# Half projections between the passes of 32x32 block products, and block pairs issued alternately, on eight cores

## The chip, the cores and the metric

One Trainium2 chip, all 8 cores, each with its own 2 of the 16 batch entries (256 tokens of width 256). There is no exchange between cores. The metric is the device time of the slowest core in microseconds (us).

## The reference, cut to what matters

The program is one transformer block in float32: a 16-head causal attention, then a gated delta rule (this is the part that the change touches), then a gated adapter network and a quantised feed-forward network. The gated delta rule projects the tokens to 16 key heads (q and k) and 32 value heads (v) and to a gate z, runs a causal convolution of 4 taps and SiLU over q, k and v, and then solves, for each head and each chunk of 64 tokens, a unit triangular system:

```python
A = jnp.tril(-(k_beta @ jnp.swapaxes(k, -1, -2)) * decay, -1)
T = jax.scipy.linalg.solve_triangular(eye - A, jnp.broadcast_to(eye, A.shape), lower=True)
u = T @ v_beta
w = T @ (k_beta * jnp.exp(g)[..., None])
...
v_new = u_i - w_i @ state
out_i = q_i * jnp.exp(g_i)[..., None] @ state + attn @ v_new
```

The kernel takes a batch entry (128 tokens) as one triangular system of 128 rows, which gives the same outputs.

## The kernel before, in words

**Groups and steps.** The 16 key heads are handled in 8 groups (m = 0 to 7) of 2 key heads. A group has 8 units (2 key heads, 2 batch entries, 2 value heads each); a unit is one 128x128 triangular inverse. Groups 0 to 3 are step 0, groups 4 to 7 are step 1, since the inverse is built for 32 units at once.

**The inverse.** ScalarE copies the 32x32 diagonal blocks of Bm to diag_l (`diagonal`). VectorE transposes them to lanes (`to_lanes`, line 1338), GpSimd inverts them by forward substitution (`substitute`, lines 546 and 549), VectorE turns the result back (`from_lanes`, lines 1342 and 1343) and copies it to the diagonal of Ue (`spread`, line 1358). Then TensorE joins blocks. `first_of_32(f)` (stage ya) and `second_of_32(f)` (stage yb) make the off-diagonal 32x32 blocks for 16 units (f = 0, 1 in step 0 and 2, 3 in step 1); p = 0 and 1 are the two block pairs of a unit, on partitions 0 to 63 and 64 to 127. A ya product contracts over the low 32 partitions of its pair and writes the high 32; a yb step has two products, both contracting over the high 32, one writing the low 32 and one the high 32. ScalarE reads ya (`read_ya`, to Y1, which is lane_T), VectorE reads yb (`read_yb`, lines 1367 and 1368). `first_of_64` and `second_of_64` (yc, yd) do the same with 64x64 blocks. Each float32 product shows in the trace as two weight loads and two matmuls; nearly all of TensorE's products carry line 570, a helper's.

**Projections.** p (q and k), v and z are the projections of a group; each has two halves (for p and v the two tiles t, for z the two batch entries b), each half with a bank of its own. y (`project_out`) is the output projection of a group; its weights arrive through two slots of the tile wo. Some pieces of weights are split into two reduced-precision parts (`wsplit`, three products instead of one float32 product): v1, v2, z3, v4, z4, z6, z7 among them; z2 and p7 are not.

**What sets the order.** Every engine runs a list written out by hand (PE_ORDER, ACT_ORDER, DVE_ORDER, POOL_ORDER, and LOAD_ORDER for the queue of SyncE); within an engine nothing overtakes, and engines meet at semaphores. Banks of PSUM are two rings in order of use: `proj` with 3 banks (p, v, z, ea, t) and `work` with 4 (gk, vt, ya, yb, yc, yd, u, o). A stage waits until the use 3 (or 4) before it has been read. In LOAD_ORDER, `wo5` stands ahead of `small0` and `float0` (the loads of xr, agu_s, qg_s, qu_s), and `load_wo(5)` waits for the end of y3; `weight0` waits for yc7. On VectorE, quant0 to quant10 (lines 1408 to 1420; they need qg_s and qu_s) stand between `ryb3` and `gate4`.

## Time and profile before

| | us |
|---|---|
| median of 3 runs | 383.07 (382.31 to 384.77) |
| the profiled execution | 386.0 |
| its span, on core 6, the slowest | 384.2 |
| spans of the eight cores | 374.8 to 384.2 |
| TensorE matmul busy on core 6 | 329.8 (86%) |
| VectorE / ScalarE / GpSimd busy | 275.3 / 205.3 / 167.8 |

The profile is one execution, followed on core 6. Times count from the start of its span. "PE" is TensorE's matmul side, "PEld" its weight loads, "DVE" VectorE, "ACT" ScalarE, "POOL" GpSimd, "SPq" SyncE's queue of transfers. The granted clock is 1.00 at 2.4 GHz and 0.50 at 1.2 GHz. The start of ya0 in step 0 (140.95) and that of ya2 in step 1 (257.15) are called T0 below.

### The profile page before, as it was taken

The page shows a single profiled execution, that of the slowest core. Times are in us where ns is not written, and L with a number is a line of the kernel's source. Part 1 is how long each engine was busy: PE and PEld are TensorE (multiplying, and loading weights), DVE is VectorE, ACT ScalarE, POOL GpSimd, SP SyncE. Part 2 cuts the span into 40 slices and gives each one's busy share as a digit, 9 for nine tenths or more (in the row PEclk, how much of TensorE's full clock was granted, in tenths as well). Part 3 has the DMA queues.
Part 4 walks back from the last instruction along what each step waited for, and adds up shares of the span by engine and source line. Part 5 has one row for each costly group of instructions (what it writes and reads, how often), then busy time and mean ns, then how long its engine had stood idle before and what let it go on. Part 6 is the DMA issues. An engine that isn't in the chain of part 4 may idle for free. (4 is left out here: it accounts for less than half of the span.)

```text
span 384.2 us, 7052 instructions; the slowest of 8 cores (374.8 to 384.2 us)
## 1 busy us (share of the span) xinstructions
PE 329.8 (86%) x2670; PEld 279.3 (73%) x2670; DVE 275.3 (72%) x693; ACT 205.3 (53%) x533; POOL 167.8 (44%) x216
## 2 busy tenths in 40 slices
PE   5988875858679889999899988889999879499996
PEld 5766764634578559878788966669889778379996
DVE  1366778899986898588787799785792946925913
ACT  0471576639547643168783986651035769324524
POOL 3002085773688881192211688952000044503914
PEclk9899998899969995599999999995567999879999
DMA  7901031003321220004004011125000197000000
GB/s 133 333 23 56 3 109 55 0 1 109 126 95 49 84 90 2 4 0 165 0 1 165 1 57 55 56 76 202 2 2 1 54 342 302 2 0 3 0 3 27
DMA packets 8242, 26.78 MB, mean 70 GB/s; under 512 B 1680, under 2 KB 2320, under 8 KB 7696
## 3 DMA queue, kind: packets, MB, share of 16 engines
q1 hardware_dynamic: 8064, 26.06, 19.5%
q10 hardware_dynamic: 144, 0.26, 0.8%
q8 instruction: 21, 0.34, 0.4%
q14 instruction: 13, 0.11, 0.1%
HBM read 26.06 MB, written 0.26 MB: 69 GB/s over the span
## 5 line engine op out<-in xcount | busy, mean ns | idle before, releaser
L1276 DVE SCALAR_TENSOR_TENSOR cbuf<-bank,taps,cbuf 128x254 f32<-128x254 f32 (+2 forms) x192 | 75.9, 474 | 14.7 <-ACT cbuf L943 14.6
L570 PE MATMUL bank<-xT,wraw 128*128 128x256 f32 x192 | 46.0, 386 | 6.9 <-DVE cbuf L1276 6.8
L570 PEld LDWEIGHTS bank<-xT,wraw 128*128 128x128 f32 x192 | 35.0, 190 | 15.8 <-DVE cbuf L1276 7.5
L549 POOL TENSOR_TENSOR lane_T<-lane_T,lane_p 128x31 f32<-128x31 f32 (+15 forms) x62 | 36.5, 588 | 4.9
L546 POOL TENSOR_TENSOR lane_p<-diag_u,lane_T 128x31 f32<-128x31 f32 (+15 forms) x62 | 31.3, 505 | 10.8 <-DVE diag_u L1338 6.1
L943 ACT ACTIVATE cbuf<-bank,taps 128x256 f32<-128x256 f32 x64 | 26.0, 479 | 14.6 <-PE bank L570 14.6
L570 PE MATMUL bank<-goT,wo 128*128 128x256 f32 x128 | 30.8, 396 | 1.5 <-ACT goT L943 1.5
L570 PEld LDWEIGHTS bank<-goT,wo 128*128 128x128 f32 x128 | 24.9, 198 | 6.2 <-issue 2.7
L405 POOL TENSOR_TENSOR wg_l<-wg_s,wg_h 128x2048 fp32r<-128x2048 f32 x1 | 4.5, 4532 | 50.8 <-ACT wg_h L943 50.8
L505 POOL TENSOR_TENSOR V<-upto_t,g_hi 128x512 fp32r<-128x512 f32 x16 | 16.6, 1040 | 16.6 <-PE bank L570 16.6
L570 PE MATMUL bank<-kq 128*128 128x256 f32 x64 | 20.0, 454 | 4.1 <-DVE Bm L1304 4.1
L562 POOL TENSOR_TENSOR hl_<-hT,hh_ 128x256 fp32r<-128x256 f32 x8 | 13.4, 1702 | 18.3 <-ACT hh_ L943 18.3
L514 POOL TENSOR_SCALAR_AFFINE_SELECT att<-att 128x1024 f32<-128x1024 f32 x8 | 8.7, 1090 | 28.6 <-DVE Bm L1304 28.6
L392 POOL TENSOR_TENSOR wsplit<-wraw,wsplit 128x1024 fp32r<-128x1024 f32 x3 | 7.1, 2360 | 29.8 <-ACT wsplit L943 29.8
L943 ACT ACT_TABLE_LOAD x11 | 14.1, 1283 | 11.0 <-PE bank L570 10.8
L570 PE MATMUL bank<-w_tok,Ue 128*128 128x128 f32 x128 | 18.4, 303 | 1.9 <-DVE go L1392 1.3
L570 PEld LDWEIGHTS bank<-kq 128*128 128x128 f32 x64 | 13.7, 226 | 8.1 <-DVE Bm L1304 3.5
L570 PEld LDWEIGHTS bank<-w_tok,Ue 128*128 128x128 f32 x128 | 17.7, 216 | 2.6 <-DVE go L1392 1.5
L570 PE MATMUL bank<-up,att 128*128 128x128 f32 x128 | 16.3, 280 | 3.6 <-ACT up L943 2.0
L943 ACT ACTIVATE w_tok<-bank 128x128 f32<-128x128 f32 x64 | 16.9, 317 | 4.6 <-PE bank L570 4.5
L943 ACT ACTIVATE up<-bank,cpos 128x128 f32<-128x128 f32 x64 | 17.7, 416 | 2.4 <-PE bank L570 2.3
L570 PE MATMUL bank<-wraw,xT 128*128 128x512 f32 x32 | 15.3, 608 | 4.2 <-ACT E L943 1.9
(247 smaller groups left out, 915.8 us busy)
## 6 DMA issues: line engine op xcount, KB each, us to landing
...
wd_s<-in_wd SPq DMA_DIRECT2D x1, 1024.0 KB, 11.1
qg_s<-in_qg SPq DMA_DIRECT2D x1, 768.0 KB, 5.8
qu_s<-in_qu SPq DMA_DIRECT2D x1, 768.0 KB, 8.4
```

Of the source, the lines that this page charges most:

```text
L392: return eng.tensor_tensor(split_part(idx, 1), wraw[:, idx % RAW_SLOTS], split_part(idx, 0).bitcast(F32), ALU.subtract)
L405: eng.tensor_tensor(w_l[:], w[:], w_h[:].bitcast(F32), ALU.subtract).then_inc(m_ad_l[n], 1)
L505: i = pool.tensor_tensor(V[:, h, half], upto, g[:, KG * m + h].bitcast(F32).rearrange("p b (h i) -> p (b h) i", i=1).broadcast_to([P, 4, P ...
L514: pool.affine_select(out=seen, in_=seen, compare_op=ALU.is_ge, fill=0.0, base=0, pattern=[[0, UG], [1, P]], channel_multiplier=-1).then_in ...
L546: pool.tensor_tensor(prod, lane_A[:, j + 1:BK, j:j + 1].broadcast_to([P, h, w]), lane_T[:, j:j + 1, 0:w].broadcast_to([P, h, w]), ALU.mult ...
L549: pool.tensor_tensor(rows, rows, prod, ALU.add).then_inc(d_solve.sem, 1)
L562: pool.tensor_tensor(hl_[:, ct, :], hT[:, ct, :], hh_[:, ct, :].bitcast(F32), ALU.subtract).then_inc(m_hl, 1)
L570: return pe.matmul(out_, lhsT, rhs, start=start, stop=stop)
L943: return act.activation(out_, in_, fn, **kw)
L1276: i = dve.scalar_tensor_tensor(out=whole[:, h].rearrange("p (b t) -> p b t", b=NB)[:, :, back:S], in0=before[:, h].rearrange("p (b t) -> p ...
```

## The change

PE_ORDER knows eight new stage names for halves: pa/pb, va/vb, za/zb (a half of a projection) and wa/wb (a half of the output projection y). In step 0 z2, which stood ahead of ya0, and p7, which stood behind u0, are cut in halves: `ya0 za2 ya1 zb2 yb0 pa7 yb1 pb7 yc0`. In step 1 y3, which stood ahead of vt7, and z6, which stood behind yb3, are cut: `ya2 wa3 ya3 wb3 yb2 za6 yb3 zb6 yc4`. ScalarE's list has silu_z2 and tap_p7 moved accordingly (rya0, silu_v3, rya1, silu_z2, tap_p7), VectorE's has the two convolutions of p7 on either side of ryb1. `first_of_32` and `second_of_32` now run over n outside and p inside, so that products of the two block pairs alternate; both banks are waited for at the start and both are signalled at the end of the pass. The order of the pieces of weights does not change. Lines beginning with @@ are places in the file.

```diff
--- before.py
+++ after.py
@@ -43,16 +43,16 @@
 
 
 PE_ORDER = """
-p0 p1 p2 gk0 p3 ea0 gk1 ea1 ss0 gk2 ea2 ss1 gk3 ea3 z0 z1 p4 ss2 v0 ss3 v1 vt0 v2 ss4 vt1 p5 vt2 p6 v3 ss5 z2 ss6 ya0 ya1 yb0
-yb1 yc0 gk4 ea4 yd0 yc1 ea5 gk5 u0 p7 yc2 yc3 o0 ea6 yd1 z3 u1 gk6 t0 ss7 o1 gk7 ea7 y0 t1 yd2 yd3 y1 u2 vt3 v4 o2 u3 z4 v5
-o3 t2 vt4 v6 y2 t3 vt5 vt6 v7 z5 y3 vt7 ya2 ya3 yb2 yb3 z6 yc4 yc5 yd4 yd5 yc6 u4 u5 o4 z7 o5 yd6 yc7 t4 y4 u6 o6 t5 yd7 y5
+p0 p1 p2 gk0 p3 ea0 gk1 ea1 ss0 gk2 ea2 ss1 gk3 ea3 z0 z1 p4 ss2 v0 ss3 v1 vt0 v2 ss4 vt1 p5 vt2 p6 v3 ss5 ss6 ya0 za2 ya1
+zb2 yb0 pa7 yb1 pb7 yc0 gk4 ea4 yd0 yc1 ea5 gk5 u0 yc2 yc3 o0 ea6 yd1 z3 u1 gk6 t0 ss7 o1 gk7 ea7 y0 t1 yd2 yd3 y1 u2 vt3 v4 o2 u3 z4 v5
+o3 t2 vt4 v6 y2 t3 vt5 vt6 v7 z5 vt7 ya2 wa3 ya3 wb3 yb2 za6 yb3 zb6 yc4 yc5 yd4 yd5 yc6 u4 u5 o4 z7 o5 yd6 yc7 t4 y4 u6 o6 t5 yd7 y5
 u7 o7 t6 y6 t7 y7
 """
 
 ACT_ORDER = """
 hi0 tap_p0 beta0 tap_p1 silu_p0 sq0 silu_p1 sq1 tap_p2 silu_p2 tap_p3 dec0 silu_p3 sq2 dec1 diag0 sq3 dec2 diag1 dec3 diag2
 silu_z0 hi8 diag3 silu_z1 tap_p4 hi9 silu_p4 tap_v0 sq4 tap_v1 silu_v0 keep0 silu_v1 tap_v2 keep1 silu_v2 tap_p5 keep2 tap_p6
-silu_p5 hi15 sq5 tap_v3 silu_p6 sq6 hi16 silu_z2 rya0 rya1 silu_v3 ryc0 dec4 ryd0 ryc1 dec5 diag4 ru0 tap_p7 ryc2 diag5 so0
+silu_p5 hi15 sq5 tap_v3 silu_p6 sq6 hi16 rya0 silu_v3 rya1 silu_z2 tap_p7 ryc0 dec4 ryd0 ryc1 dec5 diag4 ru0 ryc2 diag5 so0
 dec6 ryd1 ryc3 silu_p7 silu_z3 sq7 ru1 hi17 rt0 so1 diag6 dec7 rt1 ryd2 ryd3 diag7 ru2 keep3 tap_v4 so2 ru3 silu_z4 silu_v4
 tap_v5 so3 hi22 keep4 silu_v5 rt2 tap_v6 hi23 silu_v6 keep5 rt3 tap_v7 keep6 silu_z5 silu_v7 keep7 rya2 rya3 silu_z6 ryc4
 ryc5 ryd4 ryd5 ryc6 ru4 so4 ru5 so5 ryc7 silu_z7 rt4 ryd6 adapt0 ru6 so6 rt5 ryd7 adapt1 adapt2 ru7 so7 rt6 adapt3 rt7
@@ -61,7 +61,7 @@
 DVE_ORDER = """
 conv_p0 conv_p1 beta0 conv_p2 conv_p3 conv_p4 conv_p5 conv_p6 conv_p7 mask0 fac0 maskb0 mask1 maskb1 mask2 maskb2 mask3
 maskb3 norm0 fac1 lanes0 conv_p8 conv_p9 lo9 fac2 conv_v0 conv_v1 conv_v2 conv_v3 fac3 conv_v4 conv_v5 fac4 conv_p10 conv_p11
-conv_p12 conv_p13 fac5 conv_v6 unlane0 spread0 conv_v7 fac6 ryb0 lo16 ryb1 mask4 maskb4 mask5 maskb5 conv_p14 conv_p15 gate0
+conv_p12 conv_p13 fac5 conv_v6 unlane0 spread0 conv_v7 fac6 ryb0 lo16 conv_p14 ryb1 conv_p15 mask4 maskb4 mask5 maskb5 gate0
 mask6 fac7 maskb6 gate1 lo17 mask7 norm1 maskb7 lanes1 conv_v8 conv_v9 gate2 conv_v10 conv_v11 gate3 conv_v12 conv_v13 lo22
 lo23 conv_v14 conv_v15 unlane1 spread1 ryb2 ryb3 quant0 quant1 quant2 quant3 quant4 quant5 quant6 quant7 quant8 quant9
 quant10 gate4 quant11 gate5 quant12 quant13 gate6 adlo1 gate7
@@ -87,7 +87,16 @@
 PE_STAGES = stages(PE_ORDER)
 
 
-PIECES = [stage for stage in PE_STAGES if stage[0] in ("p", "v", "z")]
+HALVES = {"pa": ("p", 0), "pb": ("p", 1), "va": ("v", 0), "vb": ("v", 1), "za": ("z", 0), "zb": ("z", 1), "wa": ("y", 0), "wb": ("y", 1)}
+
+
+def halves(kind):
+
+    whole, half = HALVES.get(kind, (kind, None))
+    return whole, (0, 1) if half is None else (half,)
+
+
+PIECES = [(halves(kind)[0], m) for kind, m in PE_STAGES if halves(kind)[0] in ("p", "v", "z") and 0 in halves(kind)[1]]
 PIECE = {piece: idx for idx, piece in enumerate(PIECES)}
 
 CONVS = {piece: n for n, piece in enumerate(x for x in PIECES if x[0] != "z")}
@@ -357,14 +366,15 @@
 
         proj_uses, work_uses = [], []
         readers = {"z": d_zg, "ea": d_E, "t": d_goT, "gk": d_B, "vt": d_w, "u": d_up, "o": d_go, "ya": d_ya_read, "yb": d_yb_read}
-        for kind, m in PE_STAGES:
+        for stage_, m in PE_STAGES:
+            kind, hs = halves(stage_)
             uses = proj_uses if kind in ("p", "v", "ea", "t", "z") else work_uses
             if kind in ("yc", "yd"):
                 uses += [((kind, m), {"yc": d_yc_read, "yd": d_yd_read}[kind], m + 1)]
             elif kind in ("p", "v"):
-                uses += [((kind, m, t), d_conv, conv_bank(kind, m, t) + 1) for t in range(2)]
+                uses += [((kind, m, t), d_conv, conv_bank(kind, m, t) + 1) for t in hs]
             elif kind in readers:
-                uses += [((kind, m, h), readers[kind], 2 * m + h + 1) for h in range(2)]
+                uses += [((kind, m, h), readers[kind], 2 * m + h + 1) for h in hs]
         proj, work = Banks(ps[0:3], proj_uses), Banks(ps[3:7], work_uses)
         z_ring = proj
         small, y_acc = ps[7], ps[7]
@@ -689,22 +699,24 @@
                         i = mm(bank, *((w_, x_) if weights_first else (x_, w_)), c == 0 and n == 0, c == DC - 1 and n == len(parts) - 1)
                 return i
 
-            def project_qkv(kind, m):
+            def project_qkv(kind, m, tiles_=(0, 1)):
 
                 idx = PIECE[kind, m]
-                piece_ready(pe, idx)
-                for t in range(2):
+                if 0 in tiles_:
+                    piece_ready(pe, idx)
+                for t in tiles_:
                     proj.wait_free(pe, (kind, m, t))
                     for h in range(KG):
                         col = (t * KG + h) * P
                         i = products_of(proj.bank((kind, m, t))[:, h * T:(h + 1) * T], idx, True, slice(col, col + P), slice(0, T))
                     i.then_inc(d_proj.sem, 1)
 
-            def project_z(m):
+            def project_z(m, batches=(0, 1)):
 
                 idx = PIECE["z", m]
-                piece_ready(pe, idx)
-                for b in range(NB):
+                if 0 in batches:
+                    piece_ready(pe, idx)
+                for b in batches:
                     z_ring.wait_free(pe, ("z", m, b))
                     products_of(z_ring.bank(("z", m, b))[:], idx, False, slice(0, COLS), slice(b * S, (b + 1) * S)).then_inc(d_proj.sem, 1)
 
@@ -752,29 +764,30 @@
 
 
             def first_of_32(f):
+                d_unlane.wait(pe, UNLANE * (f // 2 + 1))
                 for p in range(2):
-                    lo, hi, both = slice(64 * p, 64 * p + BK), slice(64 * p + BK, 64 * p + 2 * BK), slice(64 * p, 64 * p + 2 * BK)
-                    d_unlane.wait(pe, UNLANE * (f // 2 + 1))
                     work.wait_free(pe, ("ya", f, p))
-                    bank = work.bank(("ya", f, p))
-                    for n in range(16):
+                for n in range(16):
+                    for p in range(2):
+                        lo, hi, both = slice(64 * p, 64 * p + BK), slice(64 * p + BK, 64 * p + 2 * BK), slice(64 * p, 64 * p + 2 * BK)
                         u = 16 * (f % 2) + n
                         rows = both if n == 0 else hi
-                        i = mm(bank[rows, n * BK:(n + 1) * BK], Bm[lo, u, rows], diag_l[lo, u, :], True, True)
-                    i.then_inc(d_ya.sem, 1)
+                        i = mm(work.bank(("ya", f, p))[rows, n * BK:(n + 1) * BK], Bm[lo, u, rows], diag_l[lo, u, :], True, True)
+                i.then_inc(d_ya.sem, 2)
 
             def second_of_32(f):
+                d_ya_read.wait(pe, 2 * f + 2)
                 for p in range(2):
-                    lo, hi = slice(64 * p, 64 * p + BK), slice(64 * p + BK, 64 * p + 2 * BK)
-                    d_ya_read.wait(pe, 2 * f + p + 1)
                     work.wait_free(pe, ("yb", f, p))
-                    bank = work.bank(("yb", f, p))
-                    for n in range(16):
+                for n in range(16):
+                    for p in range(2):
+                        lo, hi = slice(64 * p, 64 * p + BK), slice(64 * p + BK, 64 * p + 2 * BK)
+                        bank = work.bank(("yb", f, p))
                         u = 16 * (f % 2) + n
                         rows, units = (slice(64 * p, 64 * p + 2 * BK), slice(u, u + 2)) if n == 0 else (lo, slice(u, u + 1))
                         mm(bank[rows, n * BK:(n + 1) * BK], Y1[hi, units, :].rearrange("p a b -> p (a b)"), diag_u[hi, u, :], True, True)
                         i = mm(bank[hi, n * BK:(n + 1) * BK], diag_u[hi, u, :], Y1[hi, u, :], True, True)
-                    i.then_inc(d_yb.sem, 1)
+                i.then_inc(d_yb.sem, 2)
 
 
             def first_of_64(m):
@@ -827,12 +840,13 @@
                         i = pe.transpose(proj.bank(("t", m, h))[:, n * P:(n + 1) * P], go[:, h, n, :], ident[:])
                     i.then_inc(d_gt.sem, 1)
 
-            def project_out(m):
-
-                pe.wait_ge(wo_in[m % WO_SLOTS], 16 * (m // WO_SLOTS + 1))
+            def project_out(m, hs=(0, 1)):
+
+                if 0 in hs:
+                    pe.wait_ge(wo_in[m % WO_SLOTS], 16 * (m // WO_SLOTS + 1))
                 if m == 0:
                     d_ss_read.wait(pe, GROUPS)
-                for h in range(2):
+                for h in hs:
                     d_goT.wait(pe, 2 * m + h + 1)
                     gated = goT[:, h].rearrange("p (b n) t -> p n b t", b=NB)
                     for hh in range(HH):
@@ -840,12 +854,17 @@
                             first = (m, h, hh, e) == (0, 0, 0, 0)
                             last = (m, h, hh, e) == (GROUPS - 1, 1, HH - 1, DC - 1)
                             i = mm(y_acc[:, e * T:(e + 1) * T], wo[:, m % WO_SLOTS, h * HH + hh, e * P:(e + 1) * P], gated[:, hh], first, last)
-                i.then_inc(d_y.sem, 1)
+                if 1 in hs:
+                    i.then_inc(d_y.sem, 1)
 
             stage = {"p": lambda m: project_qkv("p", m), "v": lambda m: project_qkv("v", m), "z": project_z,
                      "ss": sums_of_squares, "ea": log_decays, "gk": products, "vt": turn_v,
                      "ya": first_of_32, "yb": second_of_32, "yc": first_of_64, "yd": second_of_64,
-                     "u": inverse_times_v, "o": attention, "t": turn_outputs, "y": project_out}
+                     "u": inverse_times_v, "o": attention, "t": turn_outputs, "y": project_out,
+                     "pa": lambda m: project_qkv("p", m, (0,)), "pb": lambda m: project_qkv("p", m, (1,)),
+                     "va": lambda m: project_qkv("v", m, (0,)), "vb": lambda m: project_qkv("v", m, (1,)),
+                     "za": lambda m: project_z(m, (0,)), "zb": lambda m: project_z(m, (1,)),
+                     "wa": lambda m: project_out(m, (0,)), "wb": lambda m: project_out(m, (1,))}
             for kind, m in PE_STAGES:
                 if (kind, m) == ("yc", 0):
                     pe.wait_ge(zeroed, 2)
```

## Rows read from the trace of the kernel before

**Rows 1.** Chain of waits that ended last, core 6: start us, us, what

```profile
257.15 37.66 PE bank L570 x516
...
297.04 0.18 DVE nt L1376
...
303.37 6.80 DMA wg_s<-in_wg
```

**Rows 2.** TensorE in step 0: start us, us, engine, line, output and inputs, count, idle before

```profile
134.41 1.96 PE L570 MATMUL bank<-wraw,xT 128*128 128x512 f32 x4
...
138.94 0.95 PE L570 MATMUL bank<-ones,go 128*128 128x1 f32 x8
...
140.95 7.47 PE L570 MATMUL bank<-diag_l,Bm 32*64 32x32 f32 x128 [1.06 <-DVE diag_u L1343]
...
172.32 3.62 PE L570 MATMUL bank<-xT,wraw 128*128 128x256 f32 x16
175.87 2.70 PE L570 MATMUL bank<-Le,Bm 64*128 64x64 f32 x32
```

**Rows 3.** Step 0 by stretches: us; PE, PEld, DVE, ACT, POOL busy (count); granted clock; DMA share; GB/s

```profile
148.35:157.10 8.75, 8.75 (x258) 8.23 (x256) 6.65 (x12) 1.78 (x3) 0.00 (x0) 0.50 0.01 4
157.10:162.92 5.82, 5.82 (x27) 4.93 (x25) 1.94 (x6) 1.88 (x2) 1.10 (x2) 0.50 0.01 4
162.92:175.66 12.74, 12.11 (x81) 9.79 (x79) 11.46 (x41) 8.01 (x20) 9.07 (x9) 1.00 0.00 0
```

**Rows 4.** The same view, stretches of step 1

```profile
264.70:273.40 8.70, 8.70 (x257) 8.21 (x256) 4.11 (x6) 0.59 (x1) 0.00 (x0) 0.50 0.04 12
273.40:278.83 5.43, 5.43 (x14) 3.80 (x12) 5.16 (x6) 0.60 (x1) 0.00 (x0) 0.50 0.00 0
```

**Rows 5.** ScalarE reads a pass of ya: core 6 in step 1, core 7 in step 0

```profile
264.77 0.59 ACT L943 ACTIVATE lane_T<-bank 32x512 f32<-32x512 f32 x1 [1.49 <-PE bank L570]
...
140.20 0.59 ACT L943 ACTIVATE lane_T<-bank 32x512 f32<-32x512 f32 x1 [0.70 <-PE bank L570]
```

**Rows 6.** TensorE in the attention, clock 1.00: products in two, one and four strips of the array

```profile
25.39 0.39 PE L570 MATMUL bank<-kTe,qTa 32*128 32x128 f32 x4
...
25.93 0.66 PE L620 MATMUL bank<-ident,prob 128*128 128x128 f32 x4
27.39 1.08 PE L570 MATMUL bank<-probT,head_rows 128*32 128x128 f32 x32 [0.80 <-DVE probT L1191]
```

**Rows 7.** VectorE in step 0

```profile
147.18 2.42 DVE L1276 SCALAR_TENSOR_TENSOR cbuf<-bank,taps,cbuf 128x254 f32<-128x254 f32 x6
...
154.27 1.23 DVE L392 TENSOR_TENSOR wsplit<-wraw,wsplit 128x1024 fp32r<-128x1024 f32 x1
...
161.59 0.29 DVE L1315 SCALAR_TENSOR_TENSOR att<-bank,ident 128x128 f32<-128x128 f32 x1 [2.98 <-PE bank L570]
...
175.66 4.74 DVE L1276 SCALAR_TENSOR_TENSOR cbuf<-bank,taps,cbuf 128x254 f32<-128x254 f32 x12
182.03 0.17 DVE L1376 SCALAR_TENSOR_TENSOR nt<-so,qeps 128x8 f32<-128x8 f32 x1 [1.63 <-ACT w_tok L943]
```

**Rows 8.** VectorE waiting between 161.7 and 176: us in total, times, longest

```profile
DVE att L1315 <- PE bank L570: 4.8, 3, 3.0
```

**Rows 9.** TensorE: y3 ahead of the block of step 1

```profile
251.43 3.62 PE L570 MATMUL bank<-goT,wo 128*128 128x256 f32 x16
```

**Rows 10.** SyncE's queue: the issue of qu_s; then the page's row of it, us to landing last

```profile
258.70 0.43 SPq L449 DMA_DIRECT2D qu_s<-in_qu  x1
...
qu_s<-in_qu SPq DMA_DIRECT2D x1, 768.0 KB, 8.4
```

**Rows 11.** VectorE in step 1: a read of yb, the first and the eleventh quant

```profile
273.52 0.70 DVE L1367 COPY Le<-bank 32x512 f32<-32x512 f32 x1 [0.81 <-PE bank L570]
...
274.95 0.96 DVE L1408 TENSOR_SCALAR q8a<-qg_s 128x1536 fp8e4<-128x1536 f32 x1
...
288.09 1.76 DVE L1414 SCALAR_TENSOR_TENSOR qm<-qu_s 128x1536 f32<-128x1536 f32 x1
```

## Prediction, made before the result was known

> **What bounds the kernel now.** I read the chain of waits first. From 257.15 it is TensorE alone for 37.66 us, that is from T0 of step 1, and it goes on through gate4 on VectorE (297.04) to the adapter's weights (303.37) [rows 1]. So in step 1 whatever shortens the block from ya2 to zb6 reaches the end, unless gate4 gets another reason to wait. Ahead of 257.15 the chain is not told, so step 0 has to be read from its queues. Its T0 (140.95) waits for VectorE's transpose, and T0 of step 1 hangs on the same work one step later, behind the substitution on GpSimd; the link from step 0 to step 1 is VectorE's list of masks, which feeds that substitution.
>
> Then the stretches: the clock is 0.50 for all of yb in both steps, for yc0 and gk4 behind it, and for all of z6 [rows 3, 4]. So the block is slow twice: its products use one strip or two of the array at a time, and they take the clock down for the full-width work behind them. In step 0 it is back at 1.00 after 5.8 us of yc0 and gk4, in step 1 only at the end of z6, 5.4 us.
>
> **Part 1, the alternation.** A pass over one pair of ya takes 0.59 + 1.49 = 2.08 us between two reads at half clock and 0.59 + 0.70 = 1.29 at full clock [rows 5]. A pass over one pair of yb takes 8.70 / 4 = 2.18 us at half clock [rows 4]; none in the trace runs at full clock. What do products in separate strips of the array cost together? The attention shows it: four products in one strip set after another take 0.66 us, four in two sets of rows 0.39, and 32 in four sets of columns 1.08 [rows 6]. With about 0.27 us of tail in each, that is 0.13, 0.03 to 0.06 and 0.025 us a product: two and four strips run side by side. By that a pass of both pairs costs what one pair costs now: ya 2.08 or 1.29, yb 2.18. The bounds for yb are 4.35 (nothing gained; its products already stand 8.70 / 256 = 0.034 us apart, and no stretch that I read is much denser) and 1.29 (full clock as for ya). I take 2.18 at either clock, as rows 6 are the nearest case with four strips.
>
> **Part 2, what is moved.** z2 halves (1.96 each, net of the tail 1.8), p7 halves (3.62 / 2 = 1.8) [rows 2], y3 halves (3.62 / 2 = 1.8) [rows 9], z6 halves (5.43 / 2 = 2.7 at half clock [rows 4], so 1.36 at full). z2 and y3 filled time in which TensorE would have waited for VectorE anyway; that cover is gone, so they now cost their full length inside the block, and TensorE idles some 5.6 us ahead of T0 in step 0 (134.41 to 140.95 less 0.95 for ss6) [rows 2]. What they pay for is the clock and the waits for reads: a pass of ya is read in 2 x 0.59 us, one of yb in 4 copies, 2.8 us [rows 5, 11], and each half projection covers about one such read.
>
> The clock: I expect it low when ya begins, since the engine has idled, and back at 1.00 at the end of the first half projection, as that is 3.6 us of full-width work at half clock and 5.4 to 5.8 us of such work brought it back before [rows 3, 4]. From there a half projection stands between any two passes, and I let it stay.
>
> **Step 1, from T0.** ya2 2.08, wa3 3.6 (half clock) = 5.7; ya3 1.29 = 7.0; wb3 1.8 = 8.8; yb2 2.18 = 11.0; za6 1.36 = 12.3; yb3 2.18 = 14.5; zb6 1.36 = 15.9. Now yc4 starts at 278.83 - 257.15 = 21.7. Gain 5.8.
>
> Not all of it arrives. The queue of SyncE holds wo5, which waits for the end of y3, ahead of qg_s and qu_s. y3 ended at 255.05 [rows 9] and qu_s landed at 258.70 + 8.4 = 267.1 [rows 10], 12.05 later. y3 now ends at T0 + 8.8, so qu_s lands at 20.8, while VectorE is through with ryb3 at 14.5 + 2.8 = 17.3. quant0 to quant10 take 274.95 to 289.85, 14.9 [rows 11], so gate4 can't start before 35.7. It started at 39.9 [rows 1] and would start at 39.9 - 5.8 = 34.1. This new wait eats 1.6: step 1 gains 4.2.
>
> **Step 0, from T0.** ya0 2.08, za2 3.6 = 5.7; ya1 7.0; zb2 8.8; yb0 11.0. pa7 needs the bank that conv_v7 frees at 149.60, T0 + 8.65 [rows 7]: no wait. rya1 stands behind silu_v3, which waits for the same convolution, and is done at about 11.1, ahead of yb1 (12.8 to 15.0); pb7 to 16.8. VectorE: ryb0 11.0 to 13.8, lo16 1.23 = 15.0, conv_p14 2.37 = 17.4, ryb1 20.2, conv_p15 22.6. The masks of groups 4 and 5 took 161.59 to 175.66, 14.07, of which 4.8 - 2.98 = 1.8 was waiting for TensorE [rows 7, 8]; TensorE is ahead now, so 12.3: done at 34.9. That is no earlier than now (34.7). But p7 stood ahead of yc2 and yc3 [rows 2], so yc3 began at 175.87 + 1.35, T0 + 36.3; now it waits only for the bank that these masks free, 34.9. o0, so0 and gate0 follow it, and gate0 already waited on them for 1.63 [rows 7]. Gain 1.4, which shifts the masks of groups 6 and 7, the substitution and T0 of step 1. The loads of pieces 17 and 18 wait for z2 and p7 on SyncE: one comes some 10 us later, the other some 17 earlier, both far from use. Copies, waits gathered at the head of a pass, and signals at its end cost nothing of their own: a half projection lies over each.
>
> **Sum.** 1.4 + 4.2 = 5.6. The profiled execution took 386.0 (span 384.2), 0.8% above the median, so 380.4 in its terms and 383.07 - 5.6 = 377.5 in the median's.
>
> **Rivals.**
> (a) *The four strips don't run side by side in yb.* For: the products already stand at 0.034 us, and no denser stretch backs my price. Then ya is 2.08 at best and yb 4.35 a pass. Step 1: yc4 at 2.08 + 3.6 + 2.08 + 1.8 + 4.35 + 1.36 + 4.35 + 1.36 = 21.0, or 23.7 if passes that long take the clock down again: a gain of 0.7 or a loss of 2.0. Step 0: yb0 ends at 13.9, VectorE is through with conv_p15 at 25.5 and with the masks at 37.8, a loss of 1.5 against 36.3. With the opening products of a pass saved (up to 0.3 each) this lies at 382 to 386.5, centre 384. Against: rows 6, 32 products in four strips in 1.08 us. The Trainium skill, "TensorE: Matmul & The Clock Gate", section "Wait — 56ns, not 53.3ns?", states that start to start never drops below about 25 ns; read as a limit across strips it gives this rival and not my forecast. By that rule, the spacing of now would be the floor; the trace agrees as far as nothing in it is denser, and has no case that breaks it.
> (b) *Slower: the clock stays at 0.50 through the whole block,* because TensorE has idled 5.6 us ahead of it and no half projection is long enough. Step 0: ya0 2.1, za2 5.7, ya1 7.8, zb2 11.4, yb0 13.5, pa7 17.1, yb1 19.3, pb7 22.9; mask4 followed yc0 by 4.5 us (157.10 to 161.59), so it starts at 27.4 instead of 20.6, the masks end at 41.5 instead of 34.7, and yc3 is 5.2 late. Step 1: 21.1 against 21.7, a gain of 0.6. Sum 4.6 slower: 387.7. It decides from the point where the clock isn't back by the end of zb2. Against: 5.4 us of z6 at half clock were enough.
> (c) *The clock never falls in the block.* Step 1: 1.29 + 1.8 + 1.29 + 1.8 = 6.2 to the end of y3, so qu_s lands at 18.2 and gate4 starts at 33.1, a gain of 6.8. Step 0: VectorE is then bound by its own list from conv_v7 on, 8.65 + 11.6 + 12.3 = 32.5, a gain of 3.8. 372.5. Against: every block of now loses the clock within its first passes.
> (d) *The alternation does nothing,* ya too stays at 4.16 a pass: (a) and some 4 more, 388. Against: the pair in two sets of rows, 0.39 against 0.66 [rows 6].
>
> **How the numbers follow.** Forecast 0.45, (a) 0.27, (b) 0.12, (c) 0.08, (d) 0.03, 0.05 for what I don't see. The forecast's own range is 375 to 380: the eight cores meet the clock's changes at different places of the block, and the slowest counts. The range to hold 8 times in 10 reaches to (c) below and over most of (a) above, 372.5 to 386. Below 379.2 or above 386.9 is a change of over 1%, about what a measurement tells from none. Faster by over 1%: most of the forecast, (c) and a part of the unseen, 0.53. Slower: (b), (d) and an edge of (a), 0.16. Within: 0.31.
>
> **What would show it.** Half: two reads of ya by ScalarE at once, 2.1 or 1.3 us after a pass began. yb2's pass near 2.2 us and not 4; clock 1.00 from wb3 on; yc4 16 us behind ya2. quant0 waiting for a transfer some 3 us; yc3 of step 0 starting with the end of the masks. The prediction is wrong if a pass of yb takes about 4 us, if the clock falls inside the block again, or if gate4 is held longer than 2 us.

## The result, and the profile after

The changed kernel takes 387.69 us (median of 4 runs, 387.02 to 389.27), the kernel before it, on the same chip, 382.69: a ratio of 1.0117, 95% interval 1.0063 to 1.0171. It is slower; 377.5 was forecast. The size of the loss rests on four runs of each kernel on one chip. The profiled execution took 387.51, its span 385.8 us on core 4, the slowest. The profiled execution of the kernel before took 386.0, longer than each of its timed runs, so the two traces differ by 1.5 us only and show a part of the loss. T0 is again the start of ya0 (137.79) and of ya2 (257.25); the latter is also called T1. In some executions the cores of one die get a lower clock, and all ratios leave these out.

TensorE of the changed kernel in step 0, core 4: start us, us, engine, line, operation, count, idle time before it and what ended it. The counts are matmul records, two to a float32 product. In the rows of the new kernels lines 580 to 582 are the helper that was line 570.

```profile
133.02 1.25 PE L580 MATMUL bank<-ones,go 128*128 128x1 f32 x8 [2.10 <-ACT go L962]
137.79 2.17 PE L580 MATMUL bank<-diag_l,Bm 32*64 32x32 f32 x64 [3.52 <-DVE diag_u L1362]
139.89 3.78 PE L580 MATMUL bank<-wraw,xT 128*128 128x512 f32 x4
143.60 1.49 PE L580 MATMUL bank<-diag_l,Bm 32*64 32x32 f32 x64
145.02 1.98 PE L580 MATMUL bank<-wraw,xT 128*128 128x512 f32 x4
...
153.37 3.00 PE L580 MATMUL bank<-xT,wraw 128*128 128x256 f32 x8
156.30 2.37 PE L580 MATMUL bank<-Le,Bm 64*128 64x64 f32 x16
...
172.83 1.39 PE L580 MATMUL bank<-Le,Bm 64*128 64x64 f32 x16 [1.68 <-DVE Bm L1323]
174.46 2.19 PE L580 MATMUL bank<-Le,Bm 64*128 64x64 f32 x16 [0.25 <-DVE Bm L1323]
176.58 3.78 PE L580 MATMUL bank<-up,att 128*128 128x128 f32 x16
```

From the top: ss6, 3.5 us idle, ya0, z2's first half at half clock, ya1, z2's second half at full clock; then pb7, yc0, yc2, yc3, o0. Both clock steps at the start came as forecast (3.78 and 1.98 us for the halves), and so did the passes of ya (2.17 and 1.49). But yc0 stands at T0 + 18.5 here, 17.5 as the mean of the cores, where the kernel before has 15.5. On this core the granted clock is 0.50 again from T0 + 16.4 to 23.2, which stretches pb7 to 3.00 us and yc0 to 2.37. And where p7 used to stand ahead of yc2 [rows 2], TensorE now waits 1.68 us for VectorE.

Stretches of the changed kernel, core 4: us; busy us (count) of PE, PEld, DVE, ACT, POOL; granted clock; DMA share; GB/s.

```profile
163.00:173.00 10.00, 7.68 (x61) 6.21 (x60) 8.99 (x32) 6.45 (x17) 8.39 (x9) 1.00 0.04 14
173.00:180.40 7.40, 7.15 (x49) 6.71 (x50) 1.41 (x5) 3.51 (x14) 1.09 (x1) 0.61 0.01 2
...
259.34:266.40 7.06, 7.06 (x85) 5.28 (x81) 4.01 (x4) 2.35 (x4) 2.12 (x1) 0.71 0.01 2
266.40:268.18 1.78, 1.78 (x129) 1.63 (x128) 0.00 (x0) 0.00 (x0) 0.00 (x0) 1.00 0.00 0
268.18:274.48 6.30, 3.16 (x107) 2.37 (x99) 2.75 (x4) 0.60 (x1) 0.00 (x0) 0.94 0.78 249
274.48:278.00 3.52, 3.52 (x43) 2.43 (x43) 2.67 (x4) 0.00 (x0) 0.00 (x0) 0.50 0.75 310
```

First two lines: TensorE is busy for 7.68 of 10 us ahead of yc2, and then the clock is low again for most of yc3 and for o0; before, the same stretch was filled for 12.11 of 12.74 us and the clock stayed at 1.00 [rows 3]. Third and fourth: wa3, ya3 and wb3, then a pass of yb over both pairs in 1.78 us at full clock, less than the 2.18 of the sum. Fifth: za6 and most of yb3, 3.16 us of work in 6.30, with the transfers at 249 GB/s. Sixth: the clock is at 0.50. Two waits in this block, of TensorE on core 4 between 256.5 and 285 (us in total, times, longest), and its rows at the end of it:

```profile
PE bank L580 <- issue: 3.1, 1, 3.1
PE bank L580 <- DVE diag_u L1362: 2.7, 1, 2.7
```

```profile
271.15 0.19 PE L580 MATMUL bank<-diag_u,lane_T 32*32 32x32 f32 x1
274.48 0.26 PE L580 MATMUL bank<-lane_T,diag_u 32*32 32x32 f32 x1 [3.14 <-issue]
...
278.01 4.66 PE L580 MATMUL bank<-Le,Bm 64*128 64x64 f32 x32
```

In the middle of the pass yb3, TensorE stops for 3.1 us and waits for nothing that the profile shows. The record after it is the 220th of yb's 256 in this step. All eight cores stop at this same record: 1.2 to 2.0 us on six of them, 3.25 and 3.33 on cores 6 and 4. (Such a hole is given here and below from the start of the record ahead of it to the start of the record behind it, 0.2 us more than the idle time in the brackets of a row.) Then zb6, yc4 and yc5 run at half clock (4.66 us for yc4 and yc5; yc2 and yc3 took 2.70 at full clock [rows 2]). On cores 0, 4 and 6 the clock stays low for 20.5 us from there, and these three have the longest spans (382.7, 385.8, 384.9; the others 376.2 to 379.3).

VectorE of the changed kernel, core 4:

```profile
278.43 0.96 DVE L1427 TENSOR_SCALAR q8a<-qg_s 128x1536 fp8e4<-128x1536 f32 x1 [0.35 <-DMA qu_s<-in_qu]
...
298.67 0.17 DVE L1395 SCALAR_TENSOR_TENSOR nt<-so,qeps 128x8 f32<-128x8 f32 x1 [5.34 <-ACT w_tok L962]
```

quant0 starts at T0 + 21.2 (20.8 was forecast), but gate4 doesn't wait for the quants: it waits 5.34 us for so4, thus for TensorE.

Places of the work as means over the eight cores of one profiled execution. T0 is that of step 0, T1 the start of ya2; yc0 and o0 count from T0; yc4, o4, quant0 and gate4 from T1. The last column is gate4 from the start of the span. T0 itself wanders by some 2 us between executions (136.8 to 139.0), in kernels too whose edits lie behind it, so 1 us in the last column is no difference; e1 and e11 are the same kernel and show what a repeat gives.

| kernel | yc0 | o0 | T1 - T0 | yc4 | o4 | quant0 | gate4 | gate4 from span start |
|---|---|---|---|---|---|---|---|---|
| before | 15.5 | 37.2 | 115.8 | 20.6 | 34.0 | 17.4 | 37.3 | 291.9 |
| changed | 17.5 | 37.3 | 117.2 | 18.8 | 34.8 | 20.5 | 38.1 | 292.8 |
| e1 alternation alone | 11.7 | 33.2 | 111.8 | 18.1 | 31.9 | 16.0 | 35.2 | 285.6 |
| e11 e1 again | 11.7 | 33.4 | 112.6 | 18.1 | 32.2 | 16.1 | 35.7 | 286.6 |
| e2 halves alone | 26.8 | 45.9 | 126.2 | 24.6 | 39.8 | 25.1 | 43.3 | 308.3 |
| e5 e1 + z2 | 15.5 | 37.4 | 116.0 | 18.1 | 32.0 | 16.3 | 35.4 | 288.9 |
| e6 e1 + p7 | 16.5 | 35.8 | 116.5 | 17.6 | 31.2 | 15.9 | 34.5 | 288.4 |
| e7 e1 + y3 | 11.7 | 32.9 | 111.5 | 21.3 | 34.7 | 21.4 | 38.1 | 287.3 |
| e8 e1 + z6 | 11.7 | 33.3 | 111.9 | 17.2 | 33.1 | 17.5 | 36.4 | 286.6 |
| e9 e1, loads held | 11.7 | 33.7 | 113.1 | 14.3 | 28.3 | 21.4 | 36.2 | 288.3 |
| e13 e1, held to yb2 | 11.7 | 33.3 | 111.9 | 14.4 | 27.8 | 14.3 | 31.1 | 280.9 |
| e14 changed, held | 17.8 | 37.1 | 117.2 | 16.0 | 30.3 | 21.9 | 36.8 | 293.0 |

### The profile page after: what moved, and what is told of

Read it like the earlier page. It is cut to its first block and busy times, and to the rows that moved or that the text cites. A ratio compares the mean times of both kernels' runs of the same rounds, so it can differ in the third digit from the quotient of the medians.

```text
span 385.8 us, 7054 instructions; the slowest of 8 cores (376.2 to 385.8 us)
## 1 busy us (share of the span) xinstructions
PE 323.0 (84%) x2670; PEld 268.6 (70%) x2670; DVE 275.1 (71%) x693; ACT 206.0 (53%) x533; POOL 167.6 (43%) x216
## 5 line engine op out<-in xcount | busy, mean ns | idle before, releaser
L1295 DVE SCALAR_TENSOR_TENSOR cbuf<-bank,taps,cbuf 128x254 f32<-128x254 f32 (+2 forms) x192 | 75.9, 473 | 14.5 <-ACT cbuf L962 14.4
L580 PE MATMUL bank<-xT,wraw 128*128 128x256 f32 x192 | 47.4, 393 | 7.5 <-DVE cbuf L1295 6.4
L580 PEld LDWEIGHTS bank<-xT,wraw 128*128 128x128 f32 x192 | 35.4, 192 | 16.7 <-DVE cbuf L1295 7.1
L559 POOL TENSOR_TENSOR lane_T<-lane_T,lane_p 128x31 f32<-128x31 f32 (+15 forms) x62 | 36.4, 588 | 4.9
L580 PE MATMUL bank<-goT,wo 128*128 128x256 f32 x128 | 32.8, 412 | 1.5 <-ACT goT L962 1.5
L580 PEld LDWEIGHTS bank<-goT,wo 128*128 128x128 f32 x128 | 25.8, 206 | 6.2 <-issue 2.2
L515 POOL TENSOR_TENSOR V<-upto_t,g_hi 128x512 fp32r<-128x512 f32 x16 | 16.6, 1040 | 21.4 <-PE bank L580 21.4
L572 POOL TENSOR_TENSOR hl_<-hT,hh_ 128x256 fp32r<-128x256 f32 x8 | 13.4, 1702 | 18.2 <-ACT hh_ L962 18.2
L580 PE MATMUL bank<-up,att 128*128 128x128 f32 x128 | 18.1, 299 | 3.7 <-ACT up L962 2.1
L580 PEld LDWEIGHTS bank<-up,att 128*128 128x128 f32 x128 | 16.8, 209 | 4.7 <-issue 4.4
L580 PE MATMUL bank<-w_tok,Ue 128*128 128x128 f32 x128 | 18.3, 302 | 1.7 <-DVE go L1411 1.1
L962 ACT ACT_TABLE_LOAD x11 | 14.1, 1283 | 9.9 <-PE bank L580 9.7
L580 PEld LDWEIGHTS bank<-w_tok,Ue 128*128 128x128 f32 x128 | 17.6, 215 | 2.4 <-DVE go L1411 1.3
L1395 DVE SCALAR_TENSOR_TENSOR nt<-so,qeps 128x8 f32<-128x8 f32 x8 | 3.3, 412 | 22.4 <-ACT w_tok L962 22.4
L402 POOL TENSOR_TENSOR wsplit<-wraw,wsplit 128x1024 fp32r<-128x1024 f32 x3 | 7.1, 2355 | 27.8 <-ACT wsplit L962 27.8
```

The source lines that it names most:

```text
L402: return eng.tensor_tensor(split_part(idx, 1), wraw[:, idx % RAW_SLOTS], split_part(idx, 0).bitcast(F32), ALU.subtract)
L515: i = pool.tensor_tensor(V[:, h, half], upto, g[:, KG * m + h].bitcast(F32).rearrange("p b (h i) -> p (b h) i", i=1).broadcast_to([P, 4, P ...
L559: pool.tensor_tensor(rows, rows, prod, ALU.add).then_inc(d_solve.sem, 1)
L572: pool.tensor_tensor(hl_[:, ct, :], hT[:, ct, :], hh_[:, ct, :].bitcast(F32), ALU.subtract).then_inc(m_hl, 1)
L580: return pe.matmul(out_, lhsT, rhs, start=start, stop=stop)
L962: return act.activation(out_, in_, fn, **kw)
```

## The experiments

**The two halves of the change.** e1 is the changed kernel with PE_ORDER, ACT_ORDER and DVE_ORDER of before. e2 keeps the new orders and takes the old loops:

```diff
-                for n in range(16):
-                    for p in range(2):
+                for p in range(2):
+                    for n in range(16):
```

> Alternating passes with the three lists of before (z2, p7, y3 and z6 whole and where they were). Theory 1, the loss comes from the placement (y3 and z2 made TensorE wait ahead of the block, p7 left a hole behind u0, and the transfers now start in the block): without it the alternation alone gains. A pass of ya takes 2.2 and one of yb about 1.9 to 3, so the block from ya2 to yb3 takes 9 to 11 us instead of 16.3, z6 starts that much earlier, and the kernel takes 377 to 380 us. Theory 2, denser products starve TensorE of instructions and lower the clock, and that alone costs what it gains: a pass of yb has holes of 1 to 3 us in which TensorE waits for nothing shown, the block takes 13 us or more, and the kernel 383 to 388 us.

> The lists of after, with the passes of before (first one block pair, then the other). Theory 1 (placement costs): y3 and z2 lengthen the blocks by about 3.6 us each at least, p7 gives some back, so it is the slowest of all, 390 to 394 us; no hole without a visible reason stands in yb. Theory 2 (density costs): it does no worse than after, 383 to 388 us.

e1: 378.41 us, ratio 0.9878 [0.9767, 0.9989]; once more beside other kernels as e11, 382.37, ratio 0.9894 [0.9831, 0.9958]. e2: 408.66, ratio 1.0532 [1.0419, 1.0645]. The alternation is a gain, 6.3 us at gate4 (5.3 in e11). With the placing on top the gain is gone: gate4 stands 0.9 us behind that of the kernel before, and 2.1 behind it if counted from T0. In the new orders the alternation is worth even more, 15.5 us against e2 (some of it the 0.81 clock that two cores of e2 met). In step 0 yc0 comes 3.8 us earlier with it, in step 1 yc4 2.5.

e1's time is that of theory 1, and so is e2's place as the slowest of all, without a hole of 0.5 us or more in yb. But e2 is well above the 390 to 394 us of theory 1; why so far stays open. And in e1 the holes that theory 2 named are there, larger than it said, and the block from ya2 to the end of yb3 takes 11.9 to 14.1 us (theory 1: 9 to 11; before: 15.5 to 16.4). The holes take a part of what the alternation gains and not all of it.

**Repairs of the changed kernel.** e3 loads wo5 behind what the quants need, e4 puts y3 back in front of vt7:

```diff
-piece23 wo4 wo5 small0 float0 weight0
+piece23 wo4 small0 float0 wo5 weight0
```

```diff
-v7 z5 vt7 ya2 wa3 ya3 wb3 yb2 za6 yb3 zb6 yc4
+v7 z5 y3 vt7 ya2 ya3 yb2 za6 yb3 zb6 yc4
```

> After, with wo5 moved behind small0 and float0 in the list of loads, so that their 2 MB start with the end of vt7, ahead of ya2, and not with the end of y3, 9 us into the block. If the transfers delay the instructions that yb3 needs, the hole of 1.2 to 3.3 us in yb3 shrinks to the 0.3 to 0.9 us that yb1 shows in step 0, the clock does not fall 15 us after ya2 on all cores, quant0 starts at T0 + 17 to 18 instead of 20.5, and the kernel takes 382 to 385 us. If the hole comes from the fetch alone, it stays at 1.2 us and more, and the time within 1 us of after's 387.7.

> After, with y3 whole and ahead of vt7 as before, and the block of step 1 as ya2 ya3 yb2 za6 yb3 zb6. Theory 1 (placement): y3 is free again where it stood, its 3.6 to 5.5 us leave the block, the transfers start ahead of it, yc4 starts 14 to 16 us after ya2 instead of 18.8 in the mean of the cores, and the kernel takes 382 to 384 us. Theory 2 (density): the block has only small products for its first 6 us, the holes and the low clock stay, and the time is within 2 us of after's.

e3: 384.45, ratio 0.9999 [0.9955, 1.0043]; quant0 at T1 + 18.3 and yc4 at 17.4. e4: 386.0, ratio 0.9981 [0.9927, 1.0035]; yc4 at 16.4. Each takes back about what the change lost and neither gets near e1: T1 - T0 stays at 117.9 and 117.4 where e1 has 111.8. In e3 the longest hole of a core in yb of step 1 falls from 1.2 to 3.3 us to 0.4 to 1.3, as expected if the transfers make it. In e4 the hole stands before the 98th record instead, 2.4 to 4.2 us on seven cores. Its yc4 is near the 14 to 16 of theory 1, but the holes stay and the time is within 2 us of the changed kernel's, as theory 2 had it.

**One placement at a time, on top of e1.**

```diff
 e5: ss5 ss6 ya0 za2 ya1 zb2 yb0      (z2 stood ahead of ss6; silu_z2 moves behind rya1)
 e6: yb0 pa7 yb1 pb7 yc0 ... u0 yc2   (p7 stood behind u0; tap_p7 and its convolutions move)
 e7: vt7 ya2 wa3 ya3 wb3 yb2 yb3      (y3 stood ahead of vt7)
 e8: yb2 za6 yb3 zb6 yc4              (z6 stood behind yb3)
```

> The kernel with the alternation alone (378.4 us), and of the four placements only z2's: its two halves between the passes of ya0 and ya1 instead of in front of the block. Offsets are means over the cores from the first product of ya in step 0 (T0); with the alternation alone yc0 starts at 11.7 and the block of step 1 (T1) at 111.8. Theory 1 (a projection that runs in front of ya0 fills time in which ya0 would wait anyway, and inside the block it is work on the path, part of it at half clock): T0 comes at most 1.5 us earlier, yc0 5 to 7.5 us later, T1 from the span's start 3 to 5 us later, time 381 to 384. Theory 2 (work moved is work moved: T0 earlier by the 3.9 us that z2 takes, yc0 later by 3.9): time 378 to 379. Theory 3 (the block is made quicker because z2 covers the reads of ya): yc0 at most 2.5 us later, time under 378.

> The alternation alone, and of the placements only p7's: its halves between yb0 and yb1 and behind yb1 instead of behind u0. Theory 1 (behind u0 p7 stood beside VectorE's masks and ScalarE's ru0, and what is left there is a hole of TensorE): yc0 3.5 to 4.5 us later than 11.7, o0 1 to 2.5 us later than 33.2, T1-T0 113 to 114, and a lower clock at T0+26 to T0+34 on some cores; time 379.5 to 381. Theory 2 (work moved costs nothing): yc0 +3.7, o0 +-0.3, T1-T0 111.8, time 378.4. Theory 3 (p7's halves cover the reads of ya and give a gain): T1-T0 under 111, time 377.

> The alternation alone, and of the placements only y3's: its halves behind ya2 and ya3 instead of in front of the block of step 1. With the alternation alone T1-T0 is 111.8, yc4 starts at T1+18.1, gate4 at T1+35.2, the last instruction ends at T1+122.9. Theory 1 (y3 filled a wait in front of the block, inside it it is work on the path, and wo5 behind it delays the quants): T1-T0 unchanged within 0.5, yc4 2 to 4 us later, quant0 at 20 to 21 instead of 16.0, gate4 +2 to +4; time 380 to 382. Theory 2 (T1 comes 3.6 us earlier and yc4 3.6 us later): 378.4.

> The alternation alone, and of the placements only z6's: its first half between yb2 and yb3 and its second behind yb3, instead of both behind yb3. Nothing is moved into the block, as z6 stood in front of yc4 already. Theory 1 (the half covers the wait of yb3 for ScalarE's read of ya3 or VectorE's of yb2): yc4 0.5 to 2 us earlier than T1+18.1, time 376.5 to 378. Theory 2 (yb3 doesn't wait for a read; what holds it is something that TensorE's own stream brings, so the half only shifts it): yc4 within 0.5 of 18.1, time 378.4. Theory 3 (the projection splits a run of small products and keeps the clock up): low clock in step 1 shorter by 2 us or more and yc4 2 us or more earlier.

Ratios: e5 0.9869 [0.9819, 0.9918], e6 0.9861 [0.9787, 0.9935], e7 0.9898 [0.9848, 0.9949]; e8 381.41 us beside 386.99 of the kernel before, with no interval. By device time none of the four costs anything: all four ratios lie beside those of e1 and e11 (0.988 and 0.989), and only all of them together show, 1.0117 instead. The single costs are read in one trace each, by places, and are no stronger than that. At gate4, against e1: z2 +3.4, p7 +2.8, y3 +1.7, z6 +1.0, none of them a gain; 8.9 as a sum, 7.2 in the changed kernel, where all four stand together. Counted from T0, which p7, y3 and z6 can't move, they are 4.3, 3.9, 2.6 and 1.3. The repeat of e1 has gate4 1.1 later than e1, so z2 and p7 stand clear of that, y3 hardly, and z6 not.

z2 makes yc0 3.8 later, its own length as theory 2 had it, but T0 comes only 0.9 earlier (within its wandering) and not 3.9, so T1 from the start of the span is 3.3 later, as theory 1 had it. y3 gives T1 nothing (0.3) and makes yc4 3.2 later, theory 1. z6 brings yc4 forward by 0.9, theory 1, and then loses 2.1 before gate4. From yc4 to gate4 it is 18.3 to 19.8 us in the kernels with z6 cut (changed, e2, e3, e4, e8) and 16.7 to 17.6 in those with z6 whole (before, e1, e5, e6, e7, e10, e11, e13). The clock is low for 52 us in e8's trace from 130 us on and for 44 in e1's: theory 3 has the wrong sign. p7 was dearer than any theory said (T1 - T0 grows by 4.7), and one reason is a wait for VectorE; rows of e6, core 3:

```profile
145.70 3.75 PE L580 MATMUL bank<-xT,wraw 128*128 128x256 f32 x8 [3.11 <-DVE cbuf L1295]
...
168.34 1.39 PE L580 MATMUL bank<-Le,Bm 64*128 64x64 f32 x16 [1.55 <-DVE Bm L1323]
169.98 2.37 PE L580 MATMUL bank<-Le,Bm 64*128 64x64 f32 x16 [0.25 <-DVE Bm L1323]
```

pa7 wants the bank that conv_v7 frees, and without z2's halves in front it comes 3.1 us too early; in the changed kernel z2's halves cover this, which is why the four costs don't add. The second and third rows are the hole that p7 leaves behind u0, and the half clock after it. The same stage o0 in e1, core 3, where p7 stands behind u0, and in e6, core 3, where it doesn't:

```profile
171.49 2.05 PE L580 MATMUL bank<-up,att 128*128 128x128 f32 x16
...
172.28 3.78 PE L580 MATMUL bank<-up,att 128*128 128x128 f32 x16
```

So it is in every trace: with p7 behind u0 (before, e1, e5, e7, e8, e10, e11, e13) o0 takes 2.05 us on all eight cores; with p7 moved (changed, e2, e3, e4, e6, e14) it takes 3.1 to 3.8 us on all but one core of one execution. In e9 and e12 it takes 2.05 us too, but on five cores that have a granted clock of 0.81 in long stretches.

**The holes.** In e1 the holes are larger than in the changed kernel, and they stand at the same records on every core: before the 98th of yb's 256 in step 1 (2.7 to 5.7 us) and before the 226th (0.7 to 1.5). 128 matmuls lie between, with their weight loads 256 instructions. e1, core 3: its stretches, and then from the DMA view what TensorE's instruction queue (q8) moved between 240.0 and 241.4, what ran between 241.4 and 257.4 with not one packet of q8, and what between 257.4 and 258.4 (packets, MB, share):

```profile
250.00:254.00 4.00, 3.85 (x198) 3.49 (x200) 3.88 (x3) 2.46 (x5) 3.83 (x2) 1.00 0.46 158
254.00:260.00 6.00, 0.55 (x59) 0.45 (x50) 2.28 (x3) 0.07 (x1) 0.36 (x1) 0.53 0.84 303
...
q8 instruction: 1, 0.02, 5.7%
...
q1 hardware_dynamic: 1005, 1.88, 35.2%
...
q1 hardware_dynamic: 73, 0.39, 96.7%
q8 instruction: 1, 0.02, 5.7%
```

```profile
259.87 0.21 PE L580 MATMUL bank<-diag_u,lane_T 32*32 32x32 f32 x1 [5.46 <-issue]
```

The packet of 16 KB runs from 257.47 to 258.38, and the 98th record starts at 259.87, 1.5 us later. In the changed kernel (core 4) a packet runs from 272.08 to 272.96, and the 220th starts at 274.48, again 1.5 later. It is so everywhere: in the traces of all 16 kernels, all cores, yb has 268 idle times of over 0.2 us in which TensorE waits for nothing shown, and each of them ends 1.2 to 1.6 us after the end of a packet of q8. In the kernel before (core 6) the packet begins at 264.99, 0.3 us into yb, whose records follow each other at 34 ns: 98 of them last 3.3 us, so it arrives in time. I took from this that TensorE ran out of instructions, because the alternating products use them up faster than they come, above all behind the loads of wo5, agu, qg and qu. The Trainium skill, "Advanced Engine Details and Errata", section "ISA Cache", states that instructions are cached in lines of 16 KB, 256 instructions. By that rule holes repeat every 128 matmuls of such a stream; the trace agrees, 98th and 226th.

The test holds those loads back until yb3 is through (e9), and e10 and e11 are its controls, the order of the loads changed and nothing changed:

```diff
                 d_y.wait(sp_, m - WO_SLOTS + 1)
+                if m == 5:
+                    d_yb.wait(sp_, GROUPS)
```

> The alternation alone, with one wait more on SP: the loads of wo5, of the small tables, of agu and of qg and qu go out only when the last product of yb3 is done, so that in step 1 no large transfer runs while TensorE works through the block products. Theory 1 (the holes of TensorE in yb2 and yb3 are its instructions coming late, 16 KB or 256 instructions at a time, behind those transfers): the holes of 2.7 to 5.7 us before the 98th product shrink to what step 0 has, 0 to 1.0 us, and those before the 226th to under 1.0 us; yc4 starts at T1+14 to T1+16 instead of 18.1; quant0 comes at T1+24 to T1+28 instead of 16.0, and if the quants don't hold gate4, gate4 starts at 31 to 33 instead of 35.2; time 374 to 378. Theory 2 (instructions come late whatever else moves): holes of 2.7 to 5.7 us as without the wait, yc4 at 18, gate4 at 35 or later; time 378 to 381. Theory 3 (the holes vanish, but the held transfers make gate4 and the experts late): yc4 14 to 16, gate4 34 or later, time 379 to 383.

> The alternation alone, with the load of wo5 behind the small tables, qg and qu instead of in front of them. Theory 1 (bytes on the way while TensorE reads its instructions set the holes): wo5's 512 KB were on the way before the block, now qg's and qu's 1.5 MB come sooner, so the holes in yb2 stay 2.7 to 5.7 us or grow; quant0 unchanged or 1 us earlier; time within 1 us of the kernel with the alternation alone. Theory 2 (the queue's order matters and not the bytes: the holes end when wo5 is through): holes under 2.5 us, yc4 2 us earlier, time 376 to 377.

> The alternation alone, run once more beside the two kernels below, since its first interval (0.9767 to 0.9989) came from four runs. Every theory: a ratio of 0.978 to 0.990, T1-T0 at 111 to 112, and in step 1 holes of 2.7 to 5.7 us before the 98th and of 0.7 to 1.5 us before the 226th of the 256 products of yb.

e9: before the 98th record 0 to 1.3 us instead of 2.7 to 5.7, before the 226th 0.7 to 1.1; yc4 at T1 + 14.3. Its longest hole before the 98th, core 2, and the next, before the 226th:

```profile
253.97 0.21 PE L582 MATMUL bank<-diag_u,lane_T 32*32 32x32 f32 x1 [1.07 <-issue]
257.42 0.21 PE L582 MATMUL bank<-diag_u,lane_T 32*32 32x32 f32 x1 [0.46 <-issue]
```

e10: 2.3 to 5.4 and 0.7 to 2.6, 383.32 us beside 388.68, theory 1. e11: 1.4 to 5.2 and 0.7 to 4.0; where its first hole is short, the second is long, so that the two together take 4.1 to 5.9 us on every core, and 1.1 to 2.2 in e9. So the transfers make the holes long. e9's gain of 3.8 us at yc4 is gone at gate4, 36.2 (ratio 0.9905 [0.9848, 0.9963]): theory 3. (Without cores 0 and 1, whose mean clock was 0.80, these are 14.2 and 36.1.) VectorE of e9, core 3, its longest wait between 250 and 286 us (total, times, longest):

```profile
DVE q8a L1429 <- DMA qu_s<-in_qu: 9.5, 1, 9.5
```

quant0 comes at 21.4 and gate4 14.8 later, at 36.2, though o4 was at 28.3. This is the wait that the prediction priced, in a kernel in which TensorE is early enough for it to bind.

**Hold them, but not for long.** e12 and e13 are e1 with qg and qu first in the queue, held until yb3's end and until yb2's end. e14 is the changed kernel with e12's loads.

```diff
-piece23 wo4 wo5 small0 float0 weight0
+piece23 wo4 float0 small0 wo5 weight0
...
                 elif name == "float":
+                    d_yb.wait(sp_, GROUPS - 2)        (e13; GROUPS in e12 and e14)
```

> The alternation alone, all large loads of step 1 held until yb3's last product as in the kernel with the burst held, and their order turned: qg and qu (1.5 MB) first, then the small tables, agu and wo5. Theory 1 (gate4 starts 3.3 us behind o4 or 14.8 us behind quant0, whichever is later): yc4 at T1+14.3, o4 at 28.3, quant0 at 15 to 17 instead of 21.4, gate4 at 31.5 to 32.5 instead of 36.2 (35.4 with the alternation alone), end 2 to 3 us earlier than with the alternation alone, ratio 0.980 to 0.986. Theory 2 (the lower clock that follows takes the gain back between gate4 and the end): gate4 31.5 to 32.5, but end-T1 within 1 us of the alternation alone, ratio 0.987 to 0.991. Theory 3 (qu's landing doesn't move with the order): quant0 at 20 or later and gate4 at 35 or later.

> As the kernel with the weights first, but held only until yb2's last product. Theory 1 (instructions come late behind large transfers): the hole before the 98th product stays at 0 to 1.3 us, the one before the 226th grows to 1.5 to 4 us since the burst starts just ahead of it, yc4 at T1+15 to T1+17, gate4 33 to 34. Theory 2 (only the first fetch suffers): both holes at 0 to 1.3 us, yc4 14.3, gate4 31.5 to 32.5.

> The changed kernel with the same hold and order of the loads: everything behind yb3's last product, qg and qu first. Theory 1 (of its loss the holes and the late quants make a part, the moved projections the rest): the hole before the 220th product falls from 1.2 to 3.3 us to under 1.0 us, yc4 from T1+18.8 to 17.5, quant0 from 20.5 to 17 to 19, gate4 from 38.1 to 35 to 36.5, T1-T0 unchanged at 117, ratio 0.997 to 1.005. Theory 2 (the holes were the whole loss): ratio 0.985 to 0.990. Theory 3 (neither matters and the clock rules): gate4 within 0.7 of 38.1, ratio 1.008 to 1.015.

e12: 379.78 us, ratio 0.9671 [0.9568, 0.9774], from two runs, gate4 at 32.4; e13: 378.42, ratio 0.9745 [0.9661, 0.9829], the kernel before 389.09 on that chip. By these ratios both beat the kernel before, and with it the change. e13: the hole before the 98th at 0 to 1.4 us and the one before the 226th at 0.7 to 1.3 on seven cores and 2.6 on one, so theory 1 held for one core in eight and theory 2 for the rest; quant0 at T1 + 14.3, gate4 at 31.1. Which of the two is better stays open. e14: holes of 0 to 0.4 us (1.4 on core 4) before the 220th, yc4 at 16.0, and yet gate4 at 36.8 behind quants that begin at 21.9: ratio 1.0091 [1.0031, 1.0151]. With its holes nearly gone the changed kernel is about as slow as with them. Its places are near those of theory 1 but for the late quants, its ratio is that of theory 3 and not the one near 1.00 that theory 1 gave; T1 - T0 stayed at 117.2, and the gain of 2.8 at yc4 went to the quants. So e14 doesn't tell what the changed kernel would do without holes and with its quants on time.

## Why the prediction was wrong

*The strips run side by side.* Right. A pass of ya over both pairs took 2.17 and 1.49 us (2.08 and 1.29 forecast), the first pass of yb 1.78 (2.18). But that yb comes in under its price is the clock's doing: the same pass without a hole takes 2.84 us at half clock (e1, step 0, six cores), where the kernel before needs 4.44 for both pairs, and 1.86 at full clock, to the end of its last record, where e2 needs 2.77. So alternating takes a third off yb at either clock, and not the half that the sum had; on ya it takes the half. Rivals (a) and (d) are out. The Trainium skill, "TensorE: Matmul & The Clock Gate", section "Wait — 56ns, not 53.3ns?", states a floor of about 25 ns from start to start; here the records of that pass follow each other at 8.6 ns (107 of them from 267.16 on), so the measurement decides: no such floor holds for records that alternate between strips.

*The clock back at the end of the first half projection.* Right: 3.78 and then 1.98 us, and through both passes of yb it mostly stayed, where e1, without halves, has it at 0.50 for nearly all of yb. *"From there ... I let it stay"*: this step failed. It fell again in both steps: in step 1 from T1 + 15 to 16.4 on, at the hole in yb3 (zb6 2.86 us instead of 1.36, yc4 and yc5 4.66), and in step 0 at yc3 or o0 on seven cores, behind the waits ahead of yc2. Before that it had fallen once already in step 0: on six cores at T0 + 26 to 29, among the waits for the masks, and on cores 4 and 7 at T0 + 16.4 and 15.5, in pb7, with no more than a halt of 0.9 us in yb1 ahead of it. That the hole alone did it in step 1 isn't shown: in e14, where seven cores have holes of 0.4 us at most, the clock still falls, at T1 + 18.4 to 22.4. Low clock behind yc4 is also where the rest of the gain went: from yc4 to o4 the changed kernel takes 16.0 us, the one before 13.4, so that a gain of 1.8 at yc4 is a loss of 0.8 at o4. Of rival (b) this is the direction, but neither its place nor its cause: it let the clock stay low from T0 to the end.

*Step 1, yc4 at T0 + 15.9.* Measured 20.8 on core 4, 18.8 as a mean. Up to the start of yb3 every term fits within 0.4 us (yb3 forecast at 12.3, measured at 12.5). The term that failed is yb3 itself, 2.18 forecast and 5.4 measured on core 4, and zb6 behind it. That instructions could be late had no term at all: this is the term that failed most, a pass put at 2.18 us with nothing for its instructions, and the runs show 1.2 to 3.3 us of hole in it. In the trace of before only short halts of 0.4 to 0.7 us before the 99th record, on three of its cores, point to it.

*"A half projection lies over each": the price of the moved work.* The gain at yc4 should have paid for y3 inside the block. e7 shows that it does not: y3 in front of T1 was free, T1 doesn't come earlier without it, and inside it costs 3.2 us at yc4. That cover was named in the prediction; what was wrong is the balance against it, since with the alternation alone the waits for reads that the halves should have covered are small (in step 0, ya0 to yc0 takes 11.7 us without any half in it).

*Step 0, gain 1.4.* Measured 0 at o0 (37.3 for 37.2) and a loss of 1.4 at T1 - T0. VectorE was through with conv_p15 at 22.8 as the mean of the cores, as forecast (22.6), but the masks ended at 35.7 (36.6 on core 4), not 34.9; before, they ended at 34.4. They still waited 1.5 us for TensorE, the wait that the sum had taken out because TensorE was "ahead". So yc3 began at T0 + 36.7 on core 4. And the hole before yc2 was seen as TensorE being ahead, not as idle time with a low clock behind it (yc3 2.19 and o0 3.78 us, where 1.39 and 2.05 are their times at full clock). p7 behind u0 had filled just that hole.

*The quants held by qu_s.* The time was right (20.5 to 21.2 for 20.8), the consequence not: gate4 came later for another reason, so the wait was covered. e9 and e14 show it binding, 14.8 to 14.9 us from quant0 to gate4.

*The sum.* It set the change against the kernel before as a whole. The comparison that mattered was between its two parts: the alternation alone was worth 6.3 us at gate4 and the placements cost 7.2 on top of it; as ratios 0.988 alone and 1.012 with them. The chances gave 0.16 to the side on which it fell.
